# Two one-column GpSimd additions ahead of every gather, in place of three ahead of every second one

### What does this kernel compute?

```python
om = conv2d(offset_feat, W_om, pad=1) + b_om[None, :, None, None]
o1, o2, mask = jnp.split(om, 3, axis=1)
...
val = gather(y0, x0) * ((1 - ly) * (1 - lx))[:, :, None] + gather(y0, x0 + 1) * ((1 - ly) * lx)[:, :, None] + gather(y0 + 1, x0) * (ly * (1 - lx))[:, :, None] + gather(y0 + 1, x0 + 1) * (ly * lx)[:, :, None]
val = val * m[:, :, None]
out = jnp.einsum('bgckhw,ogck->bohw', val, w)
```

### Which lines change?

One line of constants changes:

```diff
-RUN, RESTS = 2, 3
+RUN, RESTS = 1, 2
```

### What does the profiler show before the change?

The page is one execution under the profiler, slowest core; times in us unless marked ns, Lnnn a source line. Parts: engine busy times, 40 slices in busy tenths (PEclk is TensorE's granted clock), DMA queues, the critical chain, the costliest instruction groups (busy, mean ns, idle before and its releaser), DMA issues. The chain is left out here.

```text
span 14409.2 us, 138495 instructions
## 1 busy us (share of the span) xinstructions
PE 9470.1 (66%) x42228; PEld 3283.6 (23%) x42228; DVE 7728.6 (54%) x8925; ACT 2915.1 (20%) x3357; POOL 9819.2 (68%) x20485
## 2 busy tenths in 40 slices
PE   5666666765667666667566676666676666776653
PEld 1222222222222222222222222222222222222221
DVE  3555554555545555555555545555455554555543
ACT  2222212211122211122111222111221112221110
POOL 0567677775767667677566777767667666777678
PEclk8878878877788878788777888878787778878875
DMA  3222111112111111111211111111111111111111
GB/s 94 75 62 61 51 26 26 22 26 53 26 31 24 24 25 25 25 26 28 47 30 25 26 24 24 26 24 26 48 28 31 24 25 25 24 24 26 24 22 24
DMA packets 458202, 470.10 MB, mean 33 GB/s; under 512 B 149552, under 2 KB 273840, under 8 KB 457392
## 3 DMA queue, kind: packets, MB, share of 16 engines
q0 software_dynamic: 262144, 268.96, 9.3%
q1 hardware_dynamic: 97328, 119.95, 3.2%
q10 hardware_dynamic: 97920, 71.35, 1.6%
HBM read 390.46 MB, written 69.21 MB: 32 GB/s over the span
## 5 line engine op out<-in xcount | busy, mean ns | idle before, releaser
L392 POOL DMA_INDIRECT g<-patches,idx x8192 | 7824.4, 955 | 1908.7 <-issue 1847.7
L957 DVE TENSOR_TENSOR ring<-ring,hats 128x1024 f32<-128x1024 f32 x1024 | 1260.7, 1231 | 4518.7 <-PE ring L641 2178.8
L478 ACT ACTIVATE p<-ring 128x1024 f32<-128x1024 f32 x2048 | 2091.5, 1023 | 3991.4 <-PE ring L608 2219.4
L607 PE MATMUL ring<-q,k 128*128 128x512 bf16 x4096 | 1723.1, 421 | 1655.6 <-issue 716.3
L583 PE MATMUL ring<-k,q 128*128 128x512 bf16 x4096 | 1712.6, 515 | 1273.5 <-DVE mx L826 820.3
L826 DVE TENSOR_REDUCE mx<-ring 128x1 f32<-128x1024 f32 x2048 | 2375.7, 1218 | 309.7 <-PE ring L583 290.2
L388 POOL TENSOR_TENSOR carrier<-carrier 128x1 f32<-128x1 f32 x11776 | 1920.0, 199 | 72.3
L363 POOL TENSOR_TENSOR carrier<-carrier 128x1 f32<-128x1 f32 x512 | 102.8, 201 | 2597.2 <-DVE val L938 2195.9
L608 PE MATMUL ring<-q,k 67*128 67x512 bf16 x4096 | 1719.0, 420 | 0.0
L641 PE MATMUL ring<-fx,hats 64*128 64x512 f32 x4096 | 1241.3, 685 | 192.1 <-ACT hats L466 130.6
L663 PE MATMUL ps_o<-p,v 128*32 128x512 f32 x8192 | 1326.7, 725 | 6.7 <-ACT p L478 5.5
(11 more groups left out here) (113 smaller groups left out, 5426.8 us busy)
## 6 DMA issues: line engine op xcount, KB each, us to landing
g<-patches,idx POOLq DMA_INDIRECT x8192
patch_in<-in_fpad ACTq DMA_DIRECT2D x544, 64.0 KB
patches<-patch_out ACTq DMA_DIRECT2D x136, 256.0 KB
k<-k_parts SPq DMA_DIRECT2D x96, 256.0 KB, 6.3
q<-q_parts SPq DMA_DIRECT2D x192, 128.0 KB
k_parts<-v SPq DMA_DIRECT2D x16, 768.0 KB, 7.2
q_parts<-p SPq DMA_DIRECT2D x32, 384.0 KB, 2.6
p<-in_x SPq DMA_DIRECT2D x4, 2048.0 KB
```

What stands on the lines that cost most here:

```text
L392: nc.gpsimd.indirect_dma_start(out=g[:, part, j - CUTS[part] * GROUPS, :], out_offset=None, in_=patches[b], in_offset=bass.IndirectOffsetO ...
L478: nc.scalar.activation(p[:, n % 4, :, :], ring[u % 2][:, :, :], ACT.Exp, scale=SCALE)\
L607: mm(ring[u % 2][:, i, :], k1[:, h, n], q1[:, h, :], start=True, stop=False)
L957: then(V.tensor_tensor(cells, cells, hy[:, at * HEIGHT:(at + 1) * HEIGHT].unsqueeze(2).to_broadcast([128, HEIGHT, GC]), ALU.mult))
```

### How fast was the old version?

| engine | busy us | share of the span | instructions |
|---|---|---|---|
| TensorE matmul | 9470.1 | 66% | 42228 |
| VectorE | 7728.6 | 54% | 8925 |
| ScalarE | 2915.1 | 20% | 3357 |
| GpSimd | 9819.2 | 68% | 20485 |

### What was expected?

Attention work of TensorE, VectorE and ScalarE was taken to bound the kernel, not GpSimd's gathers. Only 6 us of the added 205 us counted on the path (15 waits, eight pairs, 0.05 us); forecast 14393 us, range 14340 to 14450 us.

### Did it help?

Faster: a run takes 11.1% less time than it did.

The changed kernel takes 12810.67 us (median of 8 runs, 12805.13 to 12813.55) beside 14404.62 us for the kernel before (14367.49 to 14454.57) on the same chip: a ratio of 0.889, 95% interval 0.8874 to 0.8906. The forecast was 14393 us with a range of 14340 to 14450 us. The change is worth 1594 us, 11.1%.

What follows compares the result with a forecast made beforehand.

Steps and rivals of the forecast that it cites:

- The cost of the change on GpSimd: In GpSimd's gather stream: every gather starts 1.46 us after the one before, a pair goes from 2.87 to 2.92 us.
- the 205 us of the prediction: Over 4096 pairs, about 205 us more work for GpSimd, nearly all fitting into its 2195.9 us of waiting.
- at most 2.5% of a stage: Gathers' effect on other engines, from sixteen maxima: 18.37 us with GpSimd idle, 18.82 gathering; the change moves a small part.
- side line: Faster side: evenly spread gathers disturb the other engines less, 50 to 100 us come back; chance of faster 0.18.

### Why was the prediction wrong?

**The main cause.** Gathers that follow each other too closely on GpSimd make TensorE's completion signals arrive late at VectorE and ScalarE, and the change moved them just far enough apart. In the kernel before, whose gathers came 1.433 us apart on average, 36% of the signals for which those engines stood waiting in the key-tile stage were over 0.3 us late, by 850 ns in the mean of all; with 1.475 us it was 2%, and 80 ns. The key-tile stage (scores, exponentials and weighted sums over 32 key tiles) went from 8959 to 7243 us, the stage of the maxima from 2867 to 2879 us. Of the signals that let a consumer start more than 5 us after the last gather, none of 119 was late in the kernel before. Further runs show that it is the distance. On one other chip the kernel before took 15349 us, and variants that differ in the additions alone took 16679 us with the gathers 1.336 us apart (one addition ahead of each), 14990 us at 1.448 us (six ahead of every fourth), 13004 us at 1.502 us (four ahead of every second) and 13877 us at 1.608 us (three ahead of each). It is not the number of additions: a single one ahead of each gather gave 14900 us when it was 64 columns wide (1.442 us) and 13000 us at 96 columns (1.506 us).

**What the prediction had right.** GpSimd's own work was not the bottleneck of the kernel before: it waited 2196 us for VectorE to free buffers, and VectorE waited only 210 us for gathered data. The cost of the change on GpSimd was about right too: forecast were 1.46 us from gather to gather, measured 1.475. In 8192 gathers that is 8192 x (1.475 - 1.433) = 344 us more, not the 205 us of the prediction.

**The step that failed.** The prediction put what the gathers do to the other engines at "at most 2.5% of a stage", of which the change would move a small part, and left it out of its sum. The 2.5% was read from two blocks of maxima on VectorE, 18.37 us with GpSimd idle and 18.82 us with it gathering. Both lengths occur after the change under steady gathers, so they measured nothing of GpSimd; and in the maxima VectorE stands waiting for TensorE at only 32 of 2048 places, so that a late signal could hardly show. In the trace of before, of the 1416 recorded signals of TensorE in the maxima that fell into streams of gathers, 99% came 14 to 15 ns behind the product. The key-tile stage, three times as long, was not compared between idle and gathering GpSimd. There the profile names no releaser (it writes "remote") for 1754.6 us of VectorE's waits before its dense product, the work on the ninth tap. That comparison, 0% late against 36%, was there to be made. In place of a small part of 2.5%, the change took 1715 us, 19%, off this stage. The prediction's side line "evenly spread gathers disturb the other engines less, and 50 to 100 us come back" had the right direction and was too small by a factor of 16 or more; and even spacing is not what did it, for gathers in pairs with four additions between the pairs took 13004 us.

**What bounds the changed kernel.** GpSimd's stream: its waits for VectorE fell from 2196 to 255 us, VectorE's for gathers rose from 210 to 673 us, and 8192 gathers at 1.475 us are 12083 us, with 389 us before the first. With three additions per gather the distance grew by 0.133 us, 1090 us in all, and the time was 1066 us above that of the change. So there are two branches: below the limit late signals cost far more than the GpSimd time saved; above it each 0.1 us between gathers costs 820 us. The change sits near the lowest point, in the measurement of the result just past the limit (12811 us), on another chip just short of it (14209 us).

**It acts like a backlog, not like a fixed price.** A pause empties it and it fills again: at 1.336 us apart, 1% of the signals were late in the first 4 us of a stream of gathers and 97% from 12 to 20 us; with 16 gathers in a burst 1.25 us apart, none of 392 in the first 4 us and 98% from 12 to 20 us; in the kernel before, 5% or less up to 12 us and 61% from 20 to 40 us.

**What it is not.** Not the gathers' own transfers: from the start of a part's first gather to its first landing it is 2.13 us (median) in the kernel before, 2.13 after and 2.11 at 1.336 us apart. Not a low clock of TensorE: with three additions per gather the mean granted clock was 0.798, as in the kernel before, and 1 of 2485 signals was late, while in the kernel before 396 of 1083 were late that came during a stream at the full clock. Not the work of VectorE: its dense product takes 1.23 us in both. Not signals in general: those that VectorE and ScalarE raise stand at most 12 ns behind the end of the instruction in 99% of the cases, in the kernel before and also at 1.336 us apart, while 1163 of TensorE's 4983 for the ring buffers (PSUM) are over 0.3 us behind the product in the kernel before, 132 of 4681 after, and 1 of 5178 with three additions per gather. Slower products alone cannot be it either, although the ends of products are modelled in a profile: between two of TensorE's signals for its ring buffers lie at least two products of 512 columns (four and more in the key-tile stage), which start 0.22 us apart in the timelines, and in the trace after only 13 of 4680 distances between such signals are under 0.7 us, 1 of them under 0.3 us. In the kernel before 112 are under 0.3 us. Those signals were held back and came together.

**What stays open.** How much of the 1715 us is waiting and how much is TensorE's clock is not separated: the mean granted clock of the key-tile stage rose from 0.88 to 0.96, and an estimate from the time at 1.2 GHz (2081 us before, 511 us after) gives at most some 780 us for it. Every timed execution here is also one for which a profiler span and a granted clock were recorded, and no run shows the kernels without that recording; whether the records of gathers and signals are themselves part of what fills up is untested (the trace of before holds 4983 of the 5609 signals of the ring buffers, so some records are lost). Which part the gathers and TensorE's signals share is not shown, nor why signals of the key-tile stage suffer first and those of the maxima only with gathers 1.336 us apart or closer (at 1.336 us their stage rose to 3161 us). The Trainium skill, page "SBUF — State Buffer", section "Who interferes with whom", says that only the port pair shared by VectorE and GpSimd causes contention and that TensorE has its read ports to itself. Nothing here contradicts that for SBUF accesses, but by that rule alone the change would have been neutral for TensorE's consumers; the measured 1715 us of the key-tile stage come from something that it does not list. The Trainium skill, page "Perfetto Trace Analysis", section "DMA Instruction — SWDGE (GPSIMD)", says that the record of such a DMA ends when the descriptors are written and not when the data has moved; the trace agrees: the record lasts 0.96 us, the first data lands 2.1 us after its start.

### What carries over to other kernels?

When GpSimd issues small indirect gathers in a stream beside dense TensorE work, the distance between them is a tuning parameter of its own: compare how long consumers wait for TensorE while GpSimd is idle and while it gathers, in the very stage that is long, before calling GpSimd harmless because it has slack. A distance larger by 0.04 us per gather was worth 11% here, on this one kernel. Leave a margin, for the limit was not the same everywhere: 1.475 us was enough on one chip, 1.471 us was not on another (14209 us), where 1.506 us was (13000 us). Once no signal is late, every further rest costs its full length.

### What did the runs show that I had not expected?

- A chip's share: the kernel before took 14405 us on one chip and 15349, 15407 and 15416 us on three others, 7% apart, and the changed kernel 12811 and 14209 us. Past the limit one sum fits all of them within 0.5%: from 12811 us at 1.475 us it gives 12811 + 8192 x 0.027 = 13032 us at 1.502 us, where 13004 us were measured on another chip.
- How steep it is: on the three chips on which the kernel before agreed within 0.5%, 1.442, 1.471, 1.502 and 1.506 us between gathers gave 14900, 14209, 13004 and 13000 us.
- GpSimd's 128x64 addition took 0.30 us and the 128x96 one 0.35 us, against 0.20 us for one column.
